# Four graph layers on eight cores: the order of work behind the second product, and where the choice of slots, the fetches, the checks and the masks stand

## What was changed

On ScalarE and TensorE, the steps of the last two row tiles (turning, support, high part) stand ahead of the third product's copies and matmuls, tiles 2 and 3 of the third product are cut differently, and the turning of tile 4 is in one piece. On VectorE the comparison of the own rows is cut in two, the verdict and the masks stand among the third sums (with four mask buffers in place of three, left out of the diff below), `slot_scales` and `d_row_out` come later in their row or a row later, and the second weight's low part later. On GpSimd gathers 4 and 5 are issued earlier and the fetches have another order. On TensorE `places`, `d_slots` and `d_turn` move from the end of a row (or, `d_turn`, from the middle of the row before) into the middle of a row. In the first product the second block is done by parts (all high, then all low), and the statistics of the weight come one row tile later. The load of `W_k` waits for the fetched rows.

The diff, without line numbers; in order: SyncE, GpSimd (two pieces), ScalarE (two), VectorE (seven), TensorE (six).

```diff
             for m in range(13, T):
                 v3_store(m)
             sp.wait_ge(S("w3_low"), 2)
+            sp.wait_ge(S("slots_in"), 2 * 16 * (CT - OWN))
             sp.dma_start(raw3, a["W_k"].rearrange("(k p) d -> p k d", p=P)).then_inc(S("raw3_in"), 16)
             sp.wait_ge(S("w3_low"), 4)
             sp.dma_start(raw3, a["W_vT"].rearrange("(k p) d -> p k d", p=P)).then_inc(S("raw3_in"), 16)
...
             pool.tensor_tensor(wtmp[2], wvar, mem.minus_half, ALU.pow).then_inc(S("w_rstd"), 1)
             for m in range(T):
 
+                if m == T - 1:
+                    gather(4)
                 pool.wait_ge(S("aggr"), m + 1)
                 chained(pool.tensor_scalar(ve, mv[:, 1:2], 1.0 + EPS / 4.0, EPS * EPS / 4.0, ALU.mult, ALU.add))
                 pool.tensor_tensor(g, ve, mem.minus_half, ALU.pow).then_inc(S("rstd"), 1)
...
                 pool.tensor_tensor(g, ve, mem.minus_half, ALU.pow).then_inc(S("rstd"), 1)
                 pool.wait_ge(S("rstd"), T + n + 1)
 
-            gather(4)
+            gather(5)
             for b in range(2):
                 pool.wait_ge(S(f"x2_stored{b}"), 16 * (T // 2))
             pool.wait_ge(S("own_b"), CT - OWN)
             x2_again(2)
             x2_again(3)
-            gather(5)
-            x2_again(4)
             pool.wait_ge(S("v3_stored"), 16 * T)
             pool.wait_ge(S("p2_done"), T)
             v3_again(2)
             v3_again(3)
             deviation(0)
             v3_again(4)
-            deviation(1)
             v3_again(5)
             v3_again(6)
             v3_again(7)
+            deviation(1)
+            x2_again(4)
             gather(6)
-            deviation(2)
             x2_again(5)
-            deviation(3)
-            deviation(4)
             gather(7)
             x2_again(6)
+            deviation(2)
             x2_again(7)
-            for n in range(5, CT + OWN):
+            for n in range(3, CT + OWN):
                 deviation(n)
 
         @block.scalar
...
                 if m and FIRST_UNITS + m <= len(CHECK_UNITS):
                     for i in CHECK_UNITS[FIRST_UNITS + m - 1]:
                         squared(i)
-                if m >= 2:
+                if 2 <= m < T - 1:
                     v3_high(m - 2)
+            qT_out(T - 2)
             turned(2, 1)
-            qT_out(T - 2)
+            v3_high(T - 3)
+            x2_store(T - 1)
+            support(T - 2)
             turned(3, 0)
+            qT_out(T - 1)
+            v3_high(T - 2)
+            support(T - 1)
             turned(3, 1)
-            support(T - 2)
-            x2_store(T - 1)
-            v3_high(T - 2)
-            qT_out(T - 1)
+            v3_high(T - 1)
             weight_high(0, 0)
             weight_high(0, 1)
-            support(T - 1)
-            v3_high(T - 1)
 
             def x3_high(n):
                 act.wait_ge(S("x3_made"), n + 1)
...
             turned(4, 0)
             turned(4, 1)
             x3_high(0)
+            xT_out(0)
             x3_high(1)
-            xT_out(0)
             turned(5, 0)
             xT_out(1)
             turned(5, 1)
+            x3_high(2)
+            x3_high(3)
             weight_high(1, 0)
             weight_high(1, 1)
-            x3_high(2)
-            x3_high(3)
             xT_out(2)
             x3_high(4)
             turned(6, 0)
...
                     v2_low(HT)
                 if i == HT + 2:
                     v2_low(HT + 1)
+                if i == HT + 3:
                     weight_deviation()
                 if i == HT + 4:
                     weight_steps()
...
                 chained(dve.tensor_scalar(f_sel, d_sel, mem.f_out, None, ALU.mult))
                 chained(dve.tensor_scalar(taken, d_sel[:, OWN:CT], 0.0, None, ALU.is_gt))
 
-            def own_compared():
+            def own_compared(tiles):
 
                 dve.wait_ge(S("slots_in"), 16 * (CT - OWN))
-                for n in range(CT - OWN):
+                for n in tiles:
                     dve.tensor_scalar(own_b[:, n, :], own_raw[:, n, :], taken[:, n:n + 1], 0.0, ALU.mult, ALU.not_equal)\
                         .then_inc(S("own_b"), 1)
 
...
 
             for m in range(T):
                 summed_up(m)
-                if m == NODES_AT:
-                    slot_scales()
                 checks = CHECK_UNITS[FIRST_UNITS + m] if FIRST_UNITS + m < len(CHECK_UNITS) else ()
                 for n in checks:
                     symmetric(n)
...
                 quantised(m)
                 if m >= 2:
                     v3_low(m - 2)
+                if m == NODES_AT:
+                    slot_scales()
                 for n in checks:
                     scaled(n)
                 if m == CHOICE_AT:
...
                 if m == CHOICE_AT + 2:
                     placed_right()
                 if m == NODES_AT + 1:
-                    d_row_out()
                     compared(2)
                 if m == NODES_AT + 2:
+                    d_row_out()
                     compared(3)
-            own_compared()
             support(T - 2)
+            own_compared(range(3))
             v3_low(T - 2)
             support(T - 1)
+            own_compared(range(3, CT - OWN))
             v3_low(T - 1)
 
             def own_rows(t):
...
             x3_summed(0)
             own_rows(2)
             x3_made(0)
+            compared(5)
+            x3_low(0)
             x3_summed(1)
-            x3_low(0)
+            own_rows(3)
             x3_made(1)
-            own_rows(3)
+            own_rows(0)
             x3_low(1)
-            compared(5)
-            own_rows(0)
             own_rows(1)
             bias_pair()
-            weight_low(1, 0)
-            weight_low(1, 1)
+            masked(0)
+            verdict()
             x3_summed(2)
             own_rows(4)
             x3_made(2)
             x3_summed(3)
             x3_low(2)
             x3_made(3)
+            compared(6)
+            x3_low(3)
             x3_summed(4)
-            x3_low(3)
-            compared(6)
+            weight_low(1, 0)
             x3_made(4)
+            weight_low(1, 1)
+            x3_low(4)
             own_rows(5)
-            x3_low(4)
             compared(7)
+            masked(1)
+            masked(2)
             x3_summed(5)
             x3_made(5)
             x3_low(5)
...
             own_rows(7)
             x3_low(6)
             t_out()
-            verdict()
-            masked(0)
-            masked(2)
             masked(3)
             scored(0)
-            masked(1)
             x3_summed(7)
             p_low(0)
             x3_made(7)
...
                 pe.wait_ge(S("r_made"), 1)
                 pe.matmul(psum[0:T, HT - 1, 0:P], r, ident_f, start=True, stop=True).then_inc(S("r_psum"), 1)
 
+            def second_block():
+
+                pe.wait_ge(S("B_made"), 2)
+                for h in range(2):
+                    pe.wait_ge(S(("v1_high", "v1_low")[h]), 2)
+                    for j in range(RESIDENT):
+                        pe.matmul(psum[:, j, :], B[:, 1, j * P:(j + 1) * P], v1[:, 1, h, :], start=False, stop=False,
+                                  skip_group_check=True)
+
             for k in range(T):
                 if k == 0:
                     first_block()
+                if k == 1:
+                    second_block()
                 pe.wait_ge(S("v1_low"), k + 1)
-                for j in range(RESIDENT if k else 0):
+                for j in range(RESIDENT if k > 1 else 0):
                     for h in range(2):
                         last = pe.matmul(psum[:, j, :], B[:, k, j * P:(j + 1) * P], v1[:, k, h, :],
                                          start=(k == 0 and h == 0), stop=(k == T - 1 and h == 1),
...
             for i in range(RESIDENT, T):
                 first = fillers[i][1] if i in fillers else 0
                 product(i - HT, i, v1, None, range(first, T), "p1_done", first)
-                if i == HT + 2:
+                if i == HT + 3:
                     pe.wait_ge(S("w_part_mean"), 1)
                     pe.wait_ge(S("w_made"), HT)
                     pe.matmul(psum[:, 3, 0:1], mem.mean_matrix[:], wmv[:, 0:1], start=True, stop=True)\
                         .then_inc(S("w_mean"), 1)
-                if i == HT + 3:
+                if i == HT + 4:
                     pe.wait_ge(S("w_part_var"), 1)
                     pe.matmul(psum[:, 3, 1:2], mem.mean_matrix[:], wtmp[3], start=True, stop=True)\
                         .then_inc(S("w_pvar"), 1)
...
                 product(SECOND + m, m, v2, ready, FIRST, "p2_done")
                 if m >= 2:
                     turn_q(m - 2)
-                if m == NODES_AT + 1:
+                if m == CHOICE_AT + 1:
+                    places()
+                if 0 <= m - CHOICE_AT - 2 - 1 < BATCHES:
+                    d_slots(m - CHOICE_AT - 3)
+                if m == NODES_AT + 2:
                     d_turn()
```

(44 more changed lines are left out.)

## The program it belongs to

```python
def reference(x, adj, ...):                       # x 2048 x 512, adj 2048 x 2048
    x = _layernorm(x + L0(x, adj), axis=-1)       # y = 1st product, 2nd product with scaled adj
    x = _layernorm(x + L1(x, adj, ...), axis=-1)
    x = _layernorm(x + L2(x, adj, ...), axis=-1)
    x = _layernorm(x + L3(x, adj, ...), axis=-1)
    return x

# L0: adj2 = scaled((A + A.T) * 0.5 + I);  y = (adj @ adj2) @ x
# L1: attention over the neighbours listed in rel_pair_index, summed over 8 heads, times x
# L2: quantised graph layer
support = matmul(act_quant(x) / act_delta, weight_quant(w_norm) / wgt_delta)
support_q = act_quant(relu(support * act_delta * wgt_delta))
output = matmul(adj / adj_scaling_factor, support_q / support_delta) * adj_scaling_factor * support_delta
# L3: attention masked by adj
z = (x @ W_q.T + b_q) @ (x @ W_k.T + b_k).T / sqrt(512)
spare_z = where(z * adj == 0, -10000, z * adj)
out = relu(softmax(spare_z, axis=1) @ (x @ W_v.T + b_v))
```

## The kernel as it stood

| what | before |
|---|---|
| time, median of 3 runs | 407.46 us |
| the profiled execution's own time | 406.07 us |
| its span (core 3, the slowest; the cores 396.3 to 404.3) | 404.3 us |
| busy: TensorE / VectorE / ScalarE / GpSimd | 362.7 / 276.8 / 169.0 / 85.6 us |
| chain that ended last: TensorE / VectorE / DMA / GpSimd | 67% / 15% / 5% / 3% |
| second product's last tile ends | 261.8 us |
| sixth tile's turning, first half (L1619) | 321.84 us |
| verdict's 19 short operations on VectorE | 355.27 to 359.30 us |
| last row's result (L1450) begins | 400.62 us |

### Its profile

One profiled execution on the slowest core, in us unless ns is written; L12 is line 12 of the kernel. 1 busy time (PEld: TensorE's weight loads), 2 busy tenths in 40 slices (PEclk: granted clock), 3 DMA queues, 4 the chain that ended last, 5 costly groups with the idle time before them and its releaser, 6 DMA issues.

```text
span 404.3 us, 5519 instructions; the slowest of 8 cores (396.3 to 404.3 us)
## 1 busy us (share of the span) xinstructions
PE 362.7 (90%) x2047; PEld 180.2 (45%) x2047; DVE 276.8 (68%) x566; ACT 169.0 (42%) x228; POOL 85.6 (21%) x152
## 2 busy tenths in 40 slices
PE   7799999998999999999999899987937699984974
PEld 5344444443444444444454454543413257644422
DVE  1678665599887598998889965654633734786354
ACT  3566665342326146655544321254223245223140
POOL 5222223200000220311321134423540530001001
PEclk9999999999999999999999899999898889996868
DMA  6999999920365768765356108675851340000001
GB/s 177 322 344 341 340 338 304 337 94 0 99 182 166 184 148 220 168 154 166 105 139 249 63 7 318 172 245 170 260 155 33 126 156 2 0 2 1 2 1 52
DMA packets 19421, 64.09 MB, mean 159 GB/s; under 512 B 2665, under 2 KB 3457, under 8 KB 16322
## 3 DMA queue, kind: packets, MB, share of 16 engines
q1 hardware_dynamic: 14834, 49.32, 40.5%
q0 software_dynamic: 2112, 10.23, 8.3%
q10 hardware_dynamic: 2448, 4.20, 2.7%
HBM read 54.80 MB, written 8.93 MB: 158 GB/s over the span
## 4 chain that ended last, share of the span: by engine, by line
PE 67%; DVE 15%; DMA 5%; issue 4%; POOL 3%; ACT 3%; SPq 0%; DVEq 0%; POOLq 0%; ACTq 0%
PE psum L1529 36%; PE psum L1510 11%; PE psum L1487 4%; PE psum L1654 3%; DMA arena<-in_adj 3%; PE psum L1562 2%; PE psum L1802 2%; DMA big<-v_scratch,arena 2%; DVE small L988 2%; PE psum L1713 1%; PE psum L1884 1%; DMA v_scratch<-big 1%; POOL big L570 1%; DVE arena L1195 1%; POOL small L578 1%
## 5 line engine op out<-in xcount | busy, mean ns | idle before, releaser
L1529 PE MATMUL psum<-big 128*128 128x512 f16 x728 | 163.7, 382 | 0.0
L1529 PEld LDWEIGHTS psum<-big 128*128 128x128 f16 x728 | 70.8, 99 | 82.6 <-issue 2.5
L1510 PE MATMUL psum<-big 128*128 128x512 f16 x210 | 47.9, 379 | 1.8 <-DVE big L855 1.8
L535 POOL TENSOR_SCALAR small<-small 128x1 f32<-128x1 f32 x16 | 10.1, 630 | 112.2 <-DVE small L989 112.1
L1510 PEld LDWEIGHTS psum<-big 128*128 128x128 f16 x210 | 19.8, 98 | 28.2 <-DVE big L855 5.6
L1654 PE MATMUL psum<-big 128*128 128x512 f16 x128 | 30.2, 383 | 0.0
L674 ACT ACTIVATE arena<-psum,small 128x512 f32<-128x512 f32 x16 | 11.0, 688 | 43.3 <-PE psum L1562 43.3
L638 ACT ACTIVATE big<-arena,small 128x512 f16<-128x512 f32 x16 | 11.4, 719 | 35.6 <-DVE arena L875 28.4
L855 DVE SCALAR_TENSOR_TENSOR big<-arena,small,big 128x512 f16<-128x512 f32 x16 | 12.0, 752 | 20.8 <-ACT big L632 20.8
L645 ACT ACTIVATE arena<-arena,small 128x2048 f32<-128x2048 f32 (+15 forms) x16 | 19.1, 1193 | 10.9 <-DVE arena L942 10.9
L577 POOL TENSOR_SCALAR small<-small 128x1 f32<-128x1 f32 x10 | 4.6, 457 | 88.4 <-DVE small L989 55.0
(11 more groups left out here) (289 smaller groups left out, 549.1 us busy)
## 6 DMA issues: line engine op xcount, KB each, us to landing
arena<-in_adj SPq DMA_DIRECT2D x12, 1024.0 KB, 12.0
arena<-in_x SPq DMA_DIRECT2D x16, 256.0 KB, 12.3
big<-in_adj SPq DMA_DIRECT2D x4, 1024.0 KB, 11.9
x_scratch<-arena ACTq DMA_DIRECT2D x16, 256.0 KB, 5.0
v_scratch<-big SPq DMA_DIRECT2D x16, 256.0 KB
arena<-in_adj SPq DMA_DIRECT2D x3, 512.0 KB, 6.9
arena<-row_scratch SPq DMA_DIRECT2D x1, 1024.0 KB
arena<-in_adjT SPq DMA_DIRECT2D x1, 1024.0 KB, 14.3
```

Source lines behind the costliest of these rows:

```text
L1510: last = pe.matmul(psum[:, j, :], B[:, k, j * P:(j + 1) * P], v1[:, k, h, :], start=(k == 0 and h == 0), stop=(k == T - 1 and h == 1), ski ...
L1529: last = pe.matmul(psum[:, bank(s), :], B[:, k, i * P:(i + 1) * P], v[:, k, h, :], start=(k == first and h == 0), stop=(k == T - 1 and h = ...
```

## Forecast, written ahead of the run

TensorE was taken to bound the kernel wherever it has work. Terms: 18 us (third stage) + 2 (verdict, masks) + 1.5 (weight statistics) - 5 (choice), some 16 us less: 391 us predicted, between 384 and 401 us.

## Measured

The edit saved 3.0% of the run time.

The changed kernel takes 394.76 us (median of 4 runs, 394.59 to 396.67) beside 407.16 us (median of 4 runs) of the kernel before: a ratio of 0.970, 95% interval 0.967 to 0.973, faster by some 12.4 us. The ratios leave out executions in which cores ran slow (one each of the experiments with the later part alone and with the choice back, and of the changed kernel's second set of runs), while the medians in the tables keep them.

What follows compares the result with a forecast made beforehand.

Steps and rivals of the forecast that it cites:

- the main mechanism: TensorE bounds the kernel wherever it has work; a move pays where TensorE idles, as between second product's end and 322 us.
- Tile 6's turning 18 us sooner by its own chain: Third product, behind the second product: turning of tile 6, at 321.84 us before, comes about 18 us sooner.
- The last value row 8 us earlier: End of second product: support for rows 14 and 15 first brings the last value row, ready at 281.1 us, some 8 us forward.
- The verdict and the masks off the late path, 2 us: VectorE ahead of the first scores: verdict and masks leave the late path, an estimated 2 us more gained.
- The weight statistics one row later, 1 to 2 us: First product: weight statistics wait one row longer and spare it 1 to 2 us.
- The choice in the middle of a row, 5 us lost: Second product: some 4.5 us standing for ranks, 2 us at the turning behind the scales' copy; less vanished waits, about 5 us lost.
- The slow starts: Second product: a slow start behind the new standing for the ranks, given no size of its own.

Runs made afterwards that it cites:

- the later part alone: Kernel before with only the later order of gathers, fetches, W_k load, third sums, comparisons, second weight's parts and turnings changed: 399.70 us, ratio 0.980.
- the choice back: Changed kernel with ranks, slot numbers, turning of the scales, slot scales and scales' copy back at their old places: 389.12 us, ratio 0.952.
- the changed kernel's second set of runs: The changed kernel, nothing altered, timed once more beside the kernel without the wait of the load of W_k: 394.48 us, ratio 0.971.

## Review

### Why the prediction came out as it did

The forecast was 391 us in a range of 384 to 401 us; measured were 394.76 us. The direction and the main mechanism were right. The gain was 12.4 us in place of 16 us. The largest miss is the cost of the choice's new places, 8.9 us in place of 5; the stretch behind the second product also gave less than counted, 14.9 us in place of 18. The measured stretches sum up to 10.2 us less and not to 12.4, as the profiled execution was the longest of the four.

**The main cause.** The kernel is faster because TensorE stands idle less between the second product and the first matmul of the query: that stretch fell from 69.2 to 54.3 us (medians over the eight cores). In the slowest cores, up to tile 6's turning, 13.2 of 16.4 us less were idle time; the other 3.2 us were the same matmuls at a granted clock of 0.96 in place of 0.91. It takes both halves of the new order. With the steps of the last two row tiles moved forward alone, the kernel took 401.4 us and the stretch 64.1 us; with the later order alone (gathers, fetches, third sums, second weight) 399.7 us and 63.6 us; the kernel before took 407.9 us beside them. The first half alone removes TensorE's wait ahead of the turning of tile 4 and leaves up to 5.69 us for the fetched value rows; the second alone removes that and leaves 2.76 us ahead of tile 4.

**Tile 6's turning 18 us sooner by its own chain.** The forecast had the turning of the third product's tile 6 come 18 us sooner. Right but for the size: on core 3 it came 60.0 us behind the second product's end before and 43.6 us after, 16.5 us sooner, and by the medians of the eight cores 15.7 us. Up to the query 14.9 us were left. A new wait stands in between that the forecast had not seen: the load of `W_k` now waits for the fetched rows and lands at 316.6 us in the slowest core, where ScalarE has its copies to make ahead of the turned rows that TensorE needs; these come 1.40 and 0.83 us late. Its price is not shown: with the load issued without that wait the stretch was 52.6 us, beside 53.2 us of the changed kernel in the same set of runs, and the time of the kernel was the same, 394.4 against 394.5 us.

**The last value row 8 us earlier.** Behind the second product's end it came 11.4 us in place of 18.5 us: 7.1 us.

**The verdict and the masks off the late path, 2 us.** The forecast took 2 us for the verdict's 19 short operations and the masks, which left VectorE's work ahead of the first scores. The stretch from the query to the last turning of x fell by 2.6 us. With the verdict alone put back there the kernel took 397.9 us, 2.4 us more by the ratios; of the 2.6 us, 1.4 us came back with it. Whether the rest is the masks' is not shown: they were not moved by themselves.

**The weight statistics one row later, 1 to 2 us.** Missed: TensorE waited 1.45 us for them before and 1.07 us in the new place, 0.4 us less. All that lies ahead of the second product's row 10 gave 0.5 us in one execution of the changed kernel and nothing in the other. The move was not run by itself.

**The choice in the middle of a row, 5 us lost. This is the step that failed.** The forecast had the matmuls that choose the six tiles stand in the middle of a row of the second product, ahead of their operands: some 4.5 us for the ranks and 2 us ahead of the turning of tile 2, less the waits that vanish at the old places. The place, the reason and the two waits were as forecast: in the slowest core TensorE stands 4.75 us for the ranks (`places`), where it stood 0.44 us, and 2.80 us ahead of tile 2's turning (2.18 to 2.80 us on the eight cores). The slow starts were the miss. The forecast names one but gives it no size, and 4.5 and 2 less the two waits of 0.44 and 1.06 us that vanish are already its 5 us. In the slowest core sixteen matmuls took 5.68 us behind the first wait and 5.30 us behind the second, in place of 3.62 us: 2.06 and 1.68 us. The sum there is 4.75 - 0.44 + 2.80 + 2.06 + 1.68 - 1.06 (the wait that vanishes at the old place of the slot numbers, `d_slots`) = 9.8 us, and its stretch from the neighbours to the product's end was 63.35 us, where 53.5 us was usual before. By the medians of the eight cores it was 8.9 us. With the choice put back at its old places the stretch was 53.5 us again and the kernel took 389.1 us, a ratio of 0.952 to the kernel before, against 0.970: the cost is shown. Some 2 us of it would be lost again behind the second product, in part at the wait for `W_k`. One core misleads here: of the eight cores before, only the slowest, whose rows the forecast rested on, had a slow start behind the 1.06 us (sixteen matmuls in 5.30 us, the stretch 55.2 against 53.5 us).

The Trainium skill says in "TensorE: Matmul & The Clock Gate", in its part on the clock gate, that the array is throttled by default and that activity releases the throttle. The trace agrees: the granted clock of the stretch with the two waits was 0.92 in core 6, and 1.00 in a core of the kernel before that had only the two short ones; one row behind the first long wait sixteen matmuls took 3.62 us again.

### What to carry to other kernels

Before work is moved to an earlier place in an in-order queue, look up when its operand is ready, and charge the engine the wait and the slow matmuls behind it: here, in the slowest core, 7.1 us of new standing cost 9.8 us, with the slow matmuls behind it and less the wait that vanished. Where several producers feed one engine through a stretch, forecast the next wait as well: each half of this change ran into the other's, and the later half into a load that it had itself put behind the fetches (5.12 us). Take terms from more than one core's timeline; the slowest core of one execution may hold a cost that the others don't have. And set an experiment beside a run of its own kernel taken with it: against an earlier execution, taking the wait off the load of `W_k` looked like 1.7 us, against the one beside it like 0.6 us.

### What the runs showed of the hardware

The same wait is not always followed by slow matmuls. In the changed kernel six of the eight cores ran the sixteen matmuls behind the wait of 2.18 to 2.80 us ahead of tile 2's turning in 5.30 us; on cores 0 and 7, behind 2.54 and 2.18 us, they took 3.62 us. And all cores wait about 2.88 us ahead of the last turning of x. Behind it, granted clock and matmuls differ from core to core; the view by windows of cores 1 and 6, from that turning to TensorE's last matmul: duration, busy time of TensorE's matmuls and weight loads, VectorE, ScalarE and GpSimd, granted clock, share and rate of the DMA engines:

```profile
353.50:380.00 26.50, 22.32 (x152) 12.07 (x152) 15.21 (x47) 8.59 (x19) 0.79 (x2) 0.87 0.00 1
```
```profile
358.60:389.00 30.40, 26.59 (x152) 14.91 (x152) 15.34 (x48) 8.90 (x19) 0.79 (x2) 0.73 0.00 1
```

The same 152 matmuls took 22.32 us at a granted clock of 0.87 and 26.59 us at 0.73. The stretch lasted 26.7 to 30.3 us on the eight cores with the same work (26.7 to 30.4 us before the change), and the slowest core of the execution was the one with the slowest end. That is up to 3.7 us of the metric. What sets it on a core is not shown.

The load of `W_k`, 1,024 KB, was issued at 299.93 us in the slowest core and landed only at 316.6 us, 16.7 us later (13.4 to 16.7 us on the eight cores), while GpSimd went on issuing gathers and fetches. What held it is not shown.
